# Node projections stored through a TensorE transpose, mask conversion 14 units ahead, and the layer epilogue packed on VectorE

**Profiler page.** The page is one execution under the profiler, slowest core; times in us unless marked ns, Lnnn a source line. Parts: engine busy times, 40 slices in busy tenths (PEclk is TensorE's granted clock), DMA queues, the critical chain, the costliest instruction groups (busy, mean ns, idle before and its releaser), DMA issues.

```text
span 761.3 us, 16422 instructions
## 1 busy us (share of the span) xinstructions
PE 630.6 (83%) x6561; PEld 598.7 (79%) x6561; DVE 622.0 (82%) x1263; ACT 472.8 (62%) x863; POOL 143.7 (19%) x120
## 2 busy tenths in 40 slices
PE   3836688787888876766999999997579999999985
PEld 2635678686877875655999999997479999999975
DVE  5689999899899997479877998887399778877782
ACT  2478567559676586176566677784287656766540
POOL 2223322514325144115000220120020000000000
PEclk9999799999999999967999999999789999999998
DMA  7998599899889910000000000000000000000000
GB/s 279 180 288 235 182 336 240 319 213 331 292 176 363 254 50 3 1 1 14 16 15 16 1 16 16 15 16 1 1 15 15 22 4 20 23 22 23 9 1 15
DMA packets 28204, 76.85 MB, mean 101 GB/s; under 512 B 15104, under 2 KB 16352, under 8 KB 19936
## 3 DMA queue, kind: packets, MB, share of 16 engines
q1 hardware_dynamic: 12096, 69.46, 29.8%
q10 hardware_dynamic: 16032, 6.34, 3.8%
HBM read 74.70 MB, written 1.10 MB: 100 GB/s over the span
## 4 chain that ended last, share of the span: by engine, by line
PE 48%; DVE 8%; issue 3%; ACT 1%; POOL 1%; ACTq 0%; DVEq 0%; POOLq 0%
PE ps L445 44%; PE ps L408 3%; PE ps L395 1%; DVE room L1049 1%; DVE room L1069 1%; DVE S L955 1%; ACT signs L694 1%; DVE yf L843 1%; DVE signs L895 1%; DVE yf L837 1%; DVE Y L852 0%; DVE S L960 0%; POOL Y L516 0%; POOL room L516 0%; DVE num L975 0%
## 5 line engine op out<-in xcount | busy, mean ns | idle before, releaser
L445 PE MATMUL ps<-Y,room 128*128 128x195 bf16 x4096 | 379.1, 254 | 67.4 <-DVE room L1049 44.0
L445 PEld LDWEIGHTS ps<-Y,room 128*128 128x128 fp8e4 x4096 | 361.4, 100 | 81.4 <-issue 63.9
L694 ACT ACTIVATE signs<-U,vc 128x512 int8<-128x512 f32 x640 | 403.5, 708 | 30.4 <-DVE room L1069 15.2
L1069 DVE SCALAR_TENSOR_TENSOR room<-mask,signs 128x512 uint32<-128x512 uint32 x192 | 139.0, 724 | 52.6 <-issue 52.1
L1049 DVE SCALAR_TENSOR_TENSOR room<-mask,room 128x512 uint32<-128x512 uint32 x192 | 138.5, 721 | 0.8
L445 PE MATMUL ps<-room 128*128 128x195 bf16 x1024 | 96.3, 254 | 9.5 <-DVE room L1049 6.0
L445 PEld LDWEIGHTS ps<-room 128*128 128x128 fp8e4 x1024 | 90.8, 100 | 12.2 <-issue 6.2
L445 PE MATMUL ps<-Yodd,room 128*128 128x195 bf16 x1024 | 91.3, 249 | 6.3 <-DVE room L1049 5.4
L445 PEld LDWEIGHTS ps<-Yodd,room 128*128 128x128 fp8e4 x1024 | 88.6, 98 | 7.6 <-issue 4.6
L604 ACT ACTIVATE hT<-ps 64x512 f32<-64x512 f32 (+1 forms) x27 | 14.7, 543 | 89.1 <-PE ps L395 89.0
L895 DVE TENSOR_SCALAR signs<-U,nvc 128x512 uint8<-128x512 f32 x128 | 66.6, 520 | 0.0
(11 more groups left out here) (113 smaller groups left out, 426.1 us busy)
## 6 DMA issues: line engine op xcount, KB each, us to landing
room<-adj_dram SPq DMA_DIRECT2D x64, 1024.0 KB, 9.1
U<-u_rows_dram ACTq DMA_DIRECT2D x24, 256.0 KB, 6.9
X<-x_dram SPq DMA_DIRECT2D x4, 256.0 KB, 4.0
out_dram<-X SPq DMA_DIRECT2D x7, 128.0 KB, 3.1
u_rows_dram<-vu ACTq DMA_DIRECT2D x17, 2.0 KB, 11.8
out_dram<-X SPq DMA_DIRECT2D x2, 64.0 KB, 1.6
rhs<-w_dram SPq DMA_DIRECT2D x1, 48.0 KB, 3.9
signs<-wT_dram SPq DMA_DIRECT2D x1, 48.0 KB, 3.5
```

The costliest lines, as they stand in the source:

```text
L445: last = pe.matmul(bank(u, i)[:, k * PARTS * E1:(k + 1) * PARTS * E1], weights(s, which, jj, i), yhat(layer, j, k), start=(j == 0 and k == ...
L694: last = act.activation(s8[:, jj * BW:(jj + 1) * BW], urow(layer, pair, u), ACT.Sign, bias=vc[:, j:j + 1])
L1069: dve.scalar_tensor_tensor(out=slot(s, 0), in0=edges(pair, g), scalar=bit, in1=signs[:, g % TSLOTS, :], op0=ALU.bitwise_and, op1=ALU.bitwi ...
```

**Old kernel.**

| | before |
|---|---|
| time, median of 3 (lowest to highest) | 761.45 us (760.15 to 762.6) |
| profiled execution, its own time | 763.08 us |
| its span | 761.3 us |
| TensorE matmul busy | 630.6 us (83%) |
| VectorE busy | 622.0 us (82%) |
| ScalarE busy | 472.8 us (62%) |
| GpSimd busy | 143.7 us (19%) |
| mean granted TensorE clock | 0.952 |

**Task.**

```python
h  = relu(layernorm(x));  wh = h @ weight_w
e  = leaky_relu((wh @ a_src)[:, None] + (wh @ a_dst)[None, :], 0.01)
x  = x + softmax(where(adj > 0, e, -1e9), axis=1) @ wh + bias
h  = relu(layernorm(x)); outs = [h]; x1 = h
for i in range(2):                      # the same mask in both
    Wh = h @ W[i]
    u, v, c = Wh @ L1[i] @ a[i], Wh @ L2[i] @ a[i], lb[i] @ a[i]
    e  = leaky_relu(u + v.T + c, 0.2)
    att = softmax(where(adj > 0, e, -9e15), axis=1)
    h  = 0.2 * x1 + 0.8 * elu(att @ Wh)
    outs.append(h)
out = x + concatenate(outs) @ mlp_w + mlp_b
```

**Patch.** Three parts. u of several blocks is transposed on TensorE, copied by VectorE to a tile with one row per 128 nodes, and stored in two batches a layer (blocks 0 and 1 to 7 for layer 0; 0 to 5 and 6 to 7 for the others) as 512-byte rows. The mask's units come in alternating order (an even block's group, then the same group of the odd block), 14 of them are converted and 7 pairs joined before the first block, and the rest run 14 units ahead in layer 0; all converts stay on VectorE (`by_act` is False). The epilogue loses GpSimd's steps: per-tile instructions with per-partition scalars take two operations in one, H is made on VectorE, and all layers have eight steps, which begin one slot earlier and hand their rows to TensorE one unit earlier. H is kept divided by 0.2, and ScalarE's copy after the transpose multiplies by 0.2.

```diff
-ROW_STEPS = (11, 9, 9)
+STEPS = 8
...
-TAKE_AT = 1
-
-
-
-
-
-SPREAD_FROM, NEXT_H_AT = 3 * 2 + 0, 3 * 6 + 0
-PE_TURN_AT, PE_PROJ_AT = 6, 7
-ELU_AT = 6
-POOL_STEPS = (4, 8, 11)
-POOL_AT = (3, 4, 5)
+TAKE_AT = 0
+AHEAD = 14
+ACT_LATE = 2
...
+SPREAD_FROM, NEXT_H_AT = 3 * 1 + 2, 3 * 5 + 1
+PE_TURN_AT, PE_PROJ_AT = 5, 6
+ELU_AT = 5
+FACTOR_AT = 5
+U_BLOCKS = (1, 6, 6)
 PE_LAST = (0, 1, 5, 6)
-ACT_TURN_AT, ACT_PROJ_AT, ACT_FETCH_AT = 0, 1, 4
+ACT_TURN_AT, ACT_PROJ_AT, ACT_FETCH_AT = 7, 0, 4
...
+        def group_of(i):
+
+            return i // 16, i % 2, i % 16 // 2
+
+        def by_act(i):
+            return False
...
+        def u_batch(layer, n):
+
+            first = U_BLOCKS[layer] * BT
+            return slice(0, first) if n == 0 else slice(first, T)
+
+        def u_batches(layer, b):
+            return 2 * layer + (1 if b < U_BLOCKS[layer] else 2)
...
+            for i in range(NB * NG):
+                pair, u, g = group_of(i)
+                if i >= STAGES:
+                    wait_converted(sp, i - STAGES)
+                sp.dma_start(stage(i % STAGES), adj[(2 * pair + u) * NG + g]).then_inc(adj_in[i % STAGES], 16)
...
+            def turn_u(layer, n):
+
+                t = u_batch(layer, n)
+                pe.transpose(bank(n if layer else 1, 3)[0:t.stop - t.start, 0:P], vu[:, t, 1], ident[:, :]).then_inc(u_turned, 1)
...
+                if b == 2:
+                    pe.wait_ge(vu_ready, 1)
+                    turn_u(0, 0)
...
+                            if g == 4 and layer < 2:
+                                pe.wait_ge(vu_ready, epi(layer, 2, 1) + 1)
+                                pe.wait_ge(row_step, rows_done(layer, 6, 1))
+                                turn_u(layer + 1, 0)
...
+                            if g == 1:
+                                pe.wait_ge(vu_ready, epi(layer, 0, 0))
+                                if not layer:
+                                    pe.wait_ge(u_copied, 1)
+                                turn_u(layer, 1)
...
-                        if layer == 0 and g in POOL_AT and not (first and not u):
-                            row_step_of_pool(POOL_STEPS[POOL_AT.index(g)], *before(pair, u))
-                    if layer == 0 and not (first and not u):
-                        keep(*before(pair, u))
-
-                def row_step_of_pool(s, pair, u):
-
-                    n = 2 * pair + u
-                    if s == 4:
-                        pool.wait_ge(mean_ready, 1)
-                        pool.wait_ge(row_step, n * ROW_STEPS[0] + s)
-                        pool.sem_inc(pool_passed, 1)
-                        last = pool.tensor_tensor(S[:, :, 0, :], mean[:, :].rearrange("p (o c) -> p o c", o=1).broadcast_to([P, BT, E1]),
...
-                        last = pool.tensor_tensor(tiles(X, pair, u), tiles(X, pair, u), num[:, :, 0:C], ALU.add)
-                    else:
-                        row_rstd(pair, u)
-                        last = pool.tensor_tensor(num[:, :, 0:C], tiles(X, pair, u), wide(mv[:, :, 0], C), ALU.subtract)
...
-                def keep(pair, u, half=None):
-
-                    t = tt(half)
-                    n = nth(pair, u, half)
-                    pool.wait_ge(h_ready, epi(0, pair, u, half) + 1)
-                    pool.sem_inc(pool_passed, 1)
-                    pool.tensor_scalar(num2[:, t, 0:C], hn[:, buf(u, half), t, :], 0.0, MIX, ALU.max, ALU.mult).then_inc(h_scaled, 1)
-                    pool.wait_ge(h_scaled, n + 1)
-                    pool.tensor_tensor(tiles(H, pair, u)[:, t, :], num2[:, t, 0:C], wide(offset[:, t], C), ALU.add).then_inc(h_kept, 1)
...
-                if 0 <= layer < 2 and half != 0:
-                    act.wait_ge(vu_ready, e + 1)
-                    act.dma_start(u_rows[bass.ds(2 * pair + u, 1), :, :].rearrange("o t p -> p (o t)"),
-                                  tiles(vu, pair, u)[:, :, 1], allow_slow_non_contiguous=True).then_inc(u_stored[u], 16)
+
+            def store_u(layer, n):
+
+                t = u_batch(layer, n)
+                act.wait_ge(u_copied, 2 * layer + n + 1)
+                act.dma_start(u_rows.rearrange("b t p -> (b t) p")[t], urows[0:t.stop - t.start, :]).then_inc(u_stored, 16)
 
             def fetch(n):
 
                 layer, b = divmod(n, NB)
-                if layer:
-                    act.wait_ge(u_stored[b % 2], urow_count(layer - 1, b // 2))
-                elif b:
-                    act.wait_ge(u_rest_stored, 16)
-                else:
-                    act.wait_ge(u_first_stored, 16)
+                act.wait_ge(u_stored, 16 * u_batches(layer, b))
...
+                    store_u(0, 0)
+                if b == 6:
                     fetch(0)
...
-            act.dma_start(u_rows[1:NB].rearrange("b t p -> p (b t)"), vu[:, BT:T, 1], allow_slow_non_contiguous=True
-                          ).then_inc(u_rest_stored, 16)
...
+                        if b == 0 and g == 4:
+                            store_u(layer, 1)
+                        if layer < 2 and b == NB - 1 and g == 6:
+                            store_u(layer + 1, 0)
+                        if b < NB - 1 and g == (6 if b == 0 else ACT_FETCH_AT):
...
+                if layer < 2:
+                    fetch(layer * NB + NB)
...
+            def convert(i):
+
+                pair, u, g = group_of(i)
+                dve.wait_ge(adj_in[i % STAGES], 16 * (i // STAGES + 1))
+                if u and i >= 4:
+                    dve.wait_ge(edges_ready, i // 2 - 1)
+                to = oddbits[:, i // 2 % 2, :] if u else edges(pair, g)
+                dve.tensor_scalar(to.bitcast(U8), stage(i % STAGES), 0.0, float(BIT[u]), ALU.is_gt, ALU.mult).then_inc(stage_read, 1)
...
+            def join(n):
+
+                pair, _, g = group_of(2 * n)
+                even, odd = edges(pair, g), oddbits[:, n % 2, :]
+                wait_converted(dve, 2 * n)
+                wait_converted(dve, 2 * n + 1)
...
+                    last = dve.tensor_tensor(even, even, odd, ALU.bitwise_or)
+                last.then_inc(edges_ready, 1)
...
+            def copy_u(layer, n):
+
+                t = u_batch(layer, n)
+                k = 2 * layer + n
+                dve.wait_ge(u_turned, k + 1)
+                if k:
+                    dve.wait_ge(u_stored, 16 * k)
+                dve.tensor_copy(urows[0:t.stop - t.start, :], bank(n if layer else 1, 3)[0:t.stop - t.start, 0:P]).then_inc(u_copied, 1)
...
+            def prep_bits(n):
+
+                i = n + 2
+                if i < AHEAD and not by_act(i):
+                    convert(i)
+                if i % 2 == 0 and i // 2 <= AHEAD // 2:
+                    join(i // 2 - 1)
...
+            for m in range(EARLY + 2):
+                if m < EARLY:
+                    q_of(0, m, m, m + 1)
+                if m == 1:
+                    copy_u(0, 0)
+                prep_bits(2 * m)
+                if 0 <= m - 1 < EARLY:
+                    product(0, m - 1)
+                prep_bits(2 * m + 1)
+                if 0 <= m - 2 < EARLY:
+                    rest(0, m - 2)
...
-                        last = dve.tensor_tensor(S[:, t, 0, :], mean[:, :].rearrange("p (o c) -> p o c", o=1).broadcast_to([P, nt, E1]),
-                                                 wide(small[:, 0, t], E1), ALU.mult)
+                        for i in range(BT)[t]:
+                            last = dve.scalar_tensor_tensor(out=num[:, i, :], in0=mean[:, :], scalar=small[:, 0, i:i + 1], in1=num[:, i, :],
+                                                            op0=ALU.mult, op1=ALU.add)
                     elif s == 5:
-                        last = dve.tensor_tensor(num[:, t, :], num[:, t, :], S[:, t, 0, :], ALU.add)
-                    elif s == 6:
...
-                        last = dve.tensor_tensor(tiles(X, pair, u)[:, t, :], tiles(X, pair, u)[:, t, :], num[:, t, 0:C], ALU.add)
-                    elif s == 9:
+                        for i in range(BT)[t]:
+                            x = tiles(X, pair, u)[:, i, :]
+                            last = dve.scalar_tensor_tensor(out=x, in0=num[:, i, 0:C], scalar=small[:, 3, i:i + 1], in1=x,
+                                                            op0=ALU.mult, op1=ALU.add)
...
-                    elif s == 11:
-                        last = dve.tensor_tensor(num[:, t, 0:C], tiles(X, pair, u)[:, t, :], wide(mv[:, t, 0], C), ALU.subtract)
...
-                        dve.tensor_tensor(hn[:, buf(u, half), t, :], num[:, t, 0:C], wide(small[:, 2, t], C), ALU.mult).then_inc(h_ready, 1)
+                        for i in range(BT)[t]:
+                            last = dve.tensor_scalar(hn[:, buf(u, half), i, :], tiles(X, pair, u)[:, i, :], mv[:, i, 0:1], small[:, 2, i:i + 1],
+                                                     ALU.subtract, ALU.mult)
+                        last.then_inc(h_ready, 1)
+                        dve.wait_ge(h_ready, epi(0, pair, u, half) + 1)
```

(73 more changed lines are left out.)

106 lines of the change are left out of this document (37 added, 69 removed).

**Effect.** About level: a run takes 0.36% less time than it did.

| | before | after |
|---|---|---|
| median of 20 runs each, us | 761.39 (759.85 to 763.09) | 758.33 (756.8 to 762.97) |
| after over before | | 0.9964 [0.9952, 0.9975] |
| profiled execution's own time, us | 763.08 | 758.32 |
| its span, us; mean granted TensorE clock | 761.3; 0.952 | 756.5; 0.956 |
| VectorE / GpSimd busy, us | see the page before | 632.9 / 99.4 |

The change gained 3.1 us, not 22. The same pair measured on two more chips gave 0.986 [0.9838, 0.9882] (769.02 to 758.07 us) and 0.9859 [0.9838, 0.9881] (768.19 to 757.25 us). The changed kernel thus took 757.3 to 758.3 us on each of these three chips; it was the kernel before that took 761 us on one chip and 765 to 769 us on three others.

What follows compares the result with a forecast made beforehand. VectorE was taken to set the pace through layer 0. The terms -7 - 11 + 6 - 3 - 6 + 1 summed to -20 us, 741 us; the forecast was 739 us, range 722 to 754, with 0.86 faster.

Steps and rivals of the forecast that it cites:

- The start: 20 to 60 us: converts and joins moved there, with 4-byte stores gone, fill about 7 us of VectorE's idle time: -7 us.
- GpSimd's waits in the epilogue: Layer 0's epilogue: VectorE's 12.0 us of waits for GpSimd mostly vanish: -11 us.
- The epilogue's instructions: Layer 0's epilogue: narrow operations and H replace wide ones on VectorE, +0.9 us a block, +6 us.
- Less contention from GpSimd: Layer 0: GpSimd's lighter load shortens VectorE's longest operations a little: -3 us.
- The layers' ends: Ends of layers: rows for TensorE to turn come two slots earlier and after fewer steps, cutting its waits: -6 us.
- Blocks without converts: Blocks that have no converts leave VectorE idle a little longer: +1 us.
- The rival: Layers 1 and 2: VectorE's lead over TensorE shrinks, 1.5 us lost in each of 16 blocks, 24 us, 765 us; slower 0.09.

Runs made afterwards that it cites:

- the wide form: Changed kernel with the old epilogue slots and, all on VectorE, pairs of wide operations over four tiles in place of per-tile ones: 755.24 us, 0.9867 of the kernel before.

**Why the prediction was wrong.**

The prediction had the mechanism right, VectorE pacing layer 0, and summed six terms to -20 us, 741 us (the forecast itself, 739 us, lies 2 us below its own sum). Measured were 758.3 us, a gain of 3.1. The main cause of the small gain: up to layer 1 the change took 13.6 us of idle time from VectorE, but gave it 7.2 us more to do, so layer 1 began only 6.3 us earlier, and layers 1 and 2 lost 1.5 of that. Of the 15 us between the forecast sum and the traces, the price of the epilogue's instructions makes 5 and the ends of the layers 6. Term by term:

- **The start, -7 us: near.** Idle time before layer 0 fell from 16.4 to 10.8 us, 5.6 us. While the first 4-byte store ran, all transfers together had moved 11 to 38 GB/s for some 7.5 us; with 512-byte rows alone in the kernel before, this went and layer 0 opened 3.1 us earlier. The Trainium skill, "DMA: Bandwidth & Descriptors", section "Specifications", puts the smallest transfer at line rate at 512 bytes, and its "Rules for kernel authors" say that a strided last dimension becomes one descriptor per element; the trace agrees: packets under 512 bytes fell from 15104 to 2586.
- **GpSimd's waits in the epilogue, -11 us: right.** Idle time between the start and the last convert fell from 14.4 to 3.4 us, 10.9 us. Moving the same wide steps from GpSimd to VectorE in one kernel was worth 6.1 us net of their own time by the medians (761.3 to 755.2), and some 4 among runs in which TensorE's mean granted clock was the same (0.953).
- **The epilogue's instructions, +6 us: the step that failed first.** They cost +11.3 us for seven blocks: 24.3 us for the packed steps and H, 13.0 us for the steps replaced, 1.6 us more a block where 0.9 was forecast. The credit for what goes came as forecast (1.87 us a block, 13.0 in all), and for two of the three packed steps the narrow price was about right (four take 0.87 us, 0.22 each, against 0.21 assumed). What was wrong is the step that makes the normalised rows: its four narrow operations take 1.44 us in the mean where 0.84 was forecast. The mean of 1.01 us for the wide step that they replace was counted as removed, but that step alone takes 0.42 us; the rest was collision with GpSimd, and the new step meets the same operation of GpSimd. The timeline shows it (start, us, engine, line). The kernel before, in the second and in a later block:

```profile
115.90 0.42 DVE L1006 TENSOR_TENSOR hn<-num,small 128x256 f32<-128x256 f32 x1 [1.62 <-POOL num L566]
```

```profile
176.71 1.25 DVE L1006 TENSOR_TENSOR hn<-num,small 128x256 f32<-128x256 f32 x1 [0.89 <-POOL num L566]
```

  With GpSimd's sum of the Y rows, the rows that TensorE multiplies, under it (L516, 1.15 us from 176.54) the step takes three times as long; so it does in five of the seven blocks (1.24 to 1.25 us). The changed kernel, without and with that sum (1.56 to 1.72 us in five of its seven):

```profile
119.80 0.98 DVE L1047 TENSOR_SCALAR hn<-X,mv,small 128x64 f32<-128x64 f32 x4 [0.15 <-POOL small L544]
```

```profile
177.99 1.57 DVE L1047 TENSOR_SCALAR hn<-X,mv,small 128x64 f32<-128x64 f32 x4 [0.15 <-POOL small L544]
```

```profile
176.97 1.86 POOL L556 TENSOR_TENSOR Yodd<-yf,Yodd 128x520 bf16<-128x520 f32 x1
```

  The Trainium skill, "SBUF — State Buffer", section "Who interferes with whom", states that VectorE and GpSimd share one pair of ports as an exclusive lock, that a VectorE operation with two inputs in SBUF contends with a GpSimd operation that reads there, and that whichever starts first blocks the other. The trace agrees for the wide step, which has two inputs there: 0.42 against 1.25 us. The packed step has one tile and two scalars a partition as inputs, which that sentence of the page does not cover; the trace shows it lengthened all the same, 0.98 against 1.57 us.
- **Less contention from GpSimd, -3 us: about right.** Everything on VectorE that isn't the epilogue took some 4 us less (7.2 - 11.3): among them the 64 converts 3.4 less (78.3 us instead of 81.7), VectorE's sums of the Y rows 1.6 less, the weight tiles 1.0 less, the joins 1.5 more. That GpSimd's lighter load did it is not shown by a run of its own.
- **The layers' ends, -6 us: nothing came.** TensorE's longest waits for the rows stayed at 6.2 and 4.7 us. The wait that was to shrink is for the last block's last rows, and its work can't begin before TensorE's last product of the layer: at the end of layer 0 the product is done at 312.4 us, VectorE works from there to 318.5 on the sums that it left, and TensorE goes on at 318.6. Before, the same chain ran from 318.7 to 324.8 us, as long. An earlier slot can't shorten it, and fewer but narrower steps did not. Elsewhere the epilogue starts earlier, but then its first step waits for TensorE's sums (35.7 us in the span, 14.5 with the old slots). With the old slots put back into the changed kernel it took 758.8 us on another chip, no clear difference; in the traces the new slots save 1.5 us in layer 0 and cost 1.4 in layer 1, less than runs of one kernel differ by.
- **Blocks without converts, +1 us: +3 us.** The last convert ends 27 us sooner, and from there to layer 1 VectorE is idle for 21.7 us instead of 18.8. This also undoes the forecast's reading that a convert moved into idle time is a gain: added to the kernel before with row stores alone, 14 units ahead took 3.7 us of idle time from the start and left 3.6 more at the end (19.5 to 23.1 us), and layer 1 began no sooner (327.1 against 326.1 us, on different chips). Three of the seven joins moved into the start also took 1.62 us instead of 0.68, with GpSimd's sums under them.

The measured terms make -5.6 - 10.9 + 11.3 - 4 + 0 + 2.9 = -6.3 us up to layer 1, and with +1.5 us behind it the 4.8 us between the two spans (the medians differ by 3.1; the profiled execution of the kernel before, 763.08 us, lies at the upper end of its runs). The forecast sum was -20.

The rival by which the time would end higher, VectorE's lead lost in layers 1 and 2 for 24 us, came to little: they took 1.5 us more in the traces of the first chip and 0.5 in those of the third.

One thing the prediction couldn't see: the kernel before took 761.4, 765.5, 769.0 and 768.2 us on four chips, the changed one 757.3 to 758.3 on three. On the chip where the kernel before took 768 us, replacing its 4-byte stores by row stores and nothing else brought 8.2 us (759.95 us), three quarters of the gain there; on the first chip the same 760 us would be a gain of 1.4, which is inferred across chips and was not measured. The 4-byte stores are the likely carrier (they landed in 12.3 us there and 11.8 on the first chip, the larger one in 19.1 and 16.2), but that alone isn't shown to make up the difference: from its opening to layer 1, layer 0 was 2.4 us longer in the trace from there (280.8 against 278.4). And the traces hold only half of it: the two profiled executions took 763.1 and 766.3 us where the medians are 761.4 and 768.2. Why the chips differ stays open.

**What to carry to other kernels.**

A long mean in a row can be a collision: look for the same instruction where nothing runs beside it, take that as its price, and ask who will meet the other engine once it is gone. Before converting waits for a second engine into work on the engine that sets the pace, set the busy time added beside the idle time removed; here the epilogue alone added 11.3 us, and idle time fell by 13.6. And work moved ahead into idle time pays only if the place that it leaves doesn't go idle: ask what the last blocks will do without it.

**What the runs showed of the hardware.**

- Four narrow operations of 64 or 65 columns with one scalar a partition take as long as two wide ones of 256 columns (0.87 us against 2 x 0.42), and four with two scalars 0.98 us; so packing saved VectorE nothing (284.3 us busy up to layer 1, 283.3 with the wide form in the same slots), and the wide form on VectorE was 3.6 us faster by the medians (755.24 against 758.8 us).
- The collision with GpSimd did not go away when the VectorE instruction that suffered it was replaced or moved: by the timelines, GpSimd's sum of the Y rows (1.1 to 2.1 us) lengthened what it met, the wide step (0.42 to 1.25 us), the packed step (0.98 to 1.57), a weight tile (0.67 to 1.62) or a join (0.68 to 1.62).
- A store of 2 to 14 KB in 4-byte pieces took 11 to 21 us to land. While the first one ran, slices of 1.5 us moved 11 to 38 GB/s in all, where the same kernel with row stores moved 208 to 437; in a place where the next fetch waits for it, such a store cost 44 us.
- The mean granted clock goes with the time in some kernels and not in others: in 20 executions of the changed kernel it was 0.952 to 0.965, with 762.97 us at 0.957 and 758.33 us at 0.965, and no relation between the two; with the old slots and the wide form it was 752.5 to 753.3 us at 0.962 to 0.965 and 757.1 to 759.0 at 0.948 to 0.953.
- The kernel with 4-byte stores differed by chip (761.4 to 769.0 us), the changed kernel, with 512-byte rows, hardly (757.3 to 758.3 us).
